# RWKV spiking block with a ternary feed-forward net: split last layer, work moved between ScalarE, VectorE and GpSimd, instruction orders laid anew

## What was changed

- Last layer: the plain float32 product with tokens on the partitions becomes `split_product` over the four blocks of W3, into a bank with channels on the partitions. Its input is split like that of the hidden layers (`high` on ScalarE, `low` on VectorE or GpSimd). ScalarE applies the output scale while it copies the result to SBUF (`output_scaled`), and TensorE turns it back to tokens (`turn_5`). The scaled copy of W3 is gone; W3 is split with the other weights at the start.
- Third norm: GpSimd's `norm_3` and `residual_3` become one VectorE pass `xres = x3 * rstd3 + xb`; the constant shift is kept apart and added in `norm_5`.
- First norm: VectorE's `norm_1` becomes a ScalarE activation with scale and bias.
- The first neuron's voltage scan reads PSUM instead of the SBUF copy.
- `bounds(0)` goes from VectorE to ScalarE, the `relu` of blocks 0 and 2 from ScalarE to VectorE. The low parts of layer 2 and 3 are shared out as VectorE 1, 3 and 1, 2, 3, GpSimd 0, 2 and 0.
- Orders: the gate and value products and `channel_v` of a group open the next turn instead of closing the present one, `turn_1` is one turn later, and the orders on all four engines differ; in the first turns the preparation of the weights sits in turn 1 for the most part.

```diff
 # TensorE
 def last_product(g):
-    after(pe, s_f0_lo, g.n + 1)
-    ...
-    pe.wait_ge(s_gelu[2], HB * g.n + HB)
-    for j in range(J):
-        for m in range(HB):
-            last = pe.matmul(p_turn[:, j * P:(j + 1) * P], hid[:, m, j * P:(j + 1) * P], w3[:, m],
-                             start=(m == 0), stop=(m == HB - 1))
-    last.then_inc(s_w3, 1)
+    after(pe, s_gelu[2], g.n, HB, 3)
+    ...
+    split_product(p_f[0][:, :], range(W3, W3 + HB), a_hi, a_lo, 3, g).then_inc(s_w3, 1)
+
+def turn_5(g):
+    pe.wait_ge(s_f_cm, g.n + 1)
+    ...
+    for j in range(J):
+        last = pe.transpose(p_turn[:, j * P:(j + 1) * P], f_cm[:, 0, j * P:(j + 1) * P], ident[:, :])
+    last.then_inc(s_turned[5], 1)
 # ScalarE
+def output_scaled(g):
+    act.wait_ge(s_w3, g.n + 1)
+    ...
+    act.activation(f_cm[:, 0], p_f[0][:, :], ACT.Copy, scale=col("w3_s")).then_inc(s_f_cm, 1)
+def norm_1(g):
+    ...
+    for j in range(J):
+        last = act.activation(n1[:, j], xa[:, g.par, j], ACT.Identity, bias=nmr1[:, j:j + 1],
+                              scale=rstd1[:, 1, j:j + 1])
+def bounds(g):
+    ...
+    act.activation(factors[:, 0], e[:, :, :], ACT.Relu).then_inc(s_bounds, 1)
 # VectorE
-def norm_1(g): ...
-    bounds(g, 0): dve.tensor_scalar(factors[:, 0], e[:, :, :], 0.0, None, ALU.max)
+def relu(g, m):          # blocks 0 and 2
+    ...
+    dve.tensor_scalar(kk[:, m], p_m[m % 2][:, :], 0.0, None, ALU.max).then_inc(s_relu[m], 1)
+def residual_3(g):
+    ...
+    for j in range(J):
+        last = dve.scalar_tensor_tensor(xres[:, g.par, j], x3[:, j], rstd3[:, j:j + 1], xb[:, g.par, j],
+                                        ALU.mult, ALU.add)
 def voltage(k, g):
-    dve.wait_ge(s_h_in[k], g.n + 1)
+    if k == 0:
+        dve.wait_ge(s_wo, g.n + 1)
+    else:
+        dve.wait_ge(s_h_in[k], g.n + 1)
     for b in range(NB):
-        last = dve.tensor_tensor_scan(volt[k][:, b], half_row[:, :], h_in[k][:, b], 0.0, ALU.mult, ALU.add)
+        fed = h_in[k][:, b] if k else p_k[:, b * T:(b + 1) * T]
+        last = dve.tensor_tensor_scan(volt[k][:, b], half_row[:, :], fed, 0.0, ALU.mult, ALU.add)
 # GpSimd
-def norm_3(g): centered(3, g, n3, x3, rstd3)
-def residual_3(g): pool.tensor_tensor(xres[:, g.par], xb[:, g.par], n3[:, :, :], ALU.add)
+def offset_1(g): nmr1 = neg_mean[1] * rstd1[:, 1]            # 128x4
+def offset_3(g): c3[:, g.par] = neg_mean[3] * rstd3          # 128x4
+def offset_5(g): shift5 = neg_mean[5] * rstd5 + c3[:, g.par] # 128x4, two steps
+def norm_5(g):
+    ...
+    for j in range(J):
+        last = pool.tensor_scalar(f_out[:, j], f_out[:, j], rstd5[:, j:j + 1], shift5[:, j:j + 1], ALU.mult, ALU.add)
 # order of TensorE in a turn, before -> after (g.n = group of that stage)
-to_gate 3, to_value 3, channel_v 3, out_product, hidden ..., turn_4, channel_k 1, 2, last_product,
-  to_gate 0, channel_v 0, channel_k 3, to_value 0, to_gate 1, channel_v 1, 2, to_value 1, to_gate 2, turn_1, to_value 2
+to_gate 0, channel_v 0, 1, to_value 0, to_gate 1, to_value 1, to_gate 2, channel_v 2, to_value 2, to_gate 3,
+  to_value 3, channel_v 3, out_product, turn_1, hidden ..., channel_k 1, 2, turn_4, last_product, channel_k 3, turn_5
```

More of the change, by code:

```diff
@@ L202, in build @@
         s_channel_in = sem("s_channel_in")
-        s_stage = [sem(f"s_stage{k}") for k in range(3)]
+        s_stage = [sem(f"s_stage{k}") for k in range(4)]
         s_pool_const = sem("s_pool_const")
@@ L207, in build @@
         s_vec = sem("s_vec")
-        s_hi_w = [sem(f"s_hi_w{k}") for k in range(3)]
-        s_lo_w = [sem(f"s_lo_w{k}") for k in range(3)]
-        s_rest = [sem(f"s_rest_w{k}") for k in range(3)]
+        s_hi_w = [sem(f"s_hi_w{k}") for k in range(4)]
+        s_lo_w = [sem(f"s_lo_w{k}") for k in range(4)]
+        s_rest = [sem(f"s_rest_w{k}") for k in range(4)]
         s_rest1 = sem("s_rest1")
@@ L219, in build @@
         s_x1 = sem("s_x1")
-        s_n = {n: sem(f"s_n{n}") for n in (1, 2, 3, 4, 5)}
-        s_turned = {n: sem(f"s_turned{n}") for n in (1, 2, 4)}
+        s_nmr1 = sem("s_nmr1")
+        s_c3 = sem("s_c3")
+        s_part5 = sem("s_part5")
+        s_shift5 = sem("s_shift5")
+        s_n = {n: sem(f"s_n{n}") for n in (1, 2, 4, 5)}
+        s_turned = {n: sem(f"s_turned{n}") for n in (1, 2, 4, 5)}
         s_z1 = sem("s_z1")
@@ L258, in build @@
         s_fk = sem("s_fk")
-        s_relu = sem("s_relu")
-        s_square = sem("s_square")
+        s_relu = [sem(f"s_relu{m}") for m in range(HB)]
+        s_square = [sem(f"s_square{m}") for m in range(HB)]
         s_fv = sem("s_fv")
@@ L270, in build @@
         s_gelu = {1: sem("s_gelu1"), 2: sem("s_gelu2")}
-        s_hi = {n: sem(f"s_hi{n}") for n in (1, 2)}
-        s_lo = {n: sem(f"s_lo{n}") for n in (1, 2)}
-        s_lo_pool = {n: sem(f"s_lo_pool{n}") for n in (1, 2)}
+        s_hi = {n: sem(f"s_hi{n}") for n in (1, 2, 3)}
+        s_lo = {n: [sem(f"s_lo{n}_{m}") for m in range(HB)] for n in (1, 2, 3)}
         s_w3 = sem("s_w3")
[L275 to L278, removed]
+        s_f_cm = sem("s_f_cm")
         s_f_out = sem("s_f_out")
@@ L291, in apart @@
             eng.sem_inc(s_apart, 1)
[L293 to L299, removed]
         def split_low(eng, layer, g, m):
@@ L312, in flat @@
             return t.rearrange("p b t -> p (b t)")
-        parts = [(kk, H1, HB * HB), (hid, H2, HB * HB), (gate, W1, 2 * HB)]
+        parts = [(kk, H1, HB * HB), (hid, H2, HB * HB), (gate, W1, 2 * HB), (f_cm, W3, HB)]
         def part(n):
@@ L492, in norm_0, with offset_1, offset_3, offset_5 @@
                 centered(1, g, x1[:, g.par], xa[:, g.par], rstd1[:, 0]).then_inc(s_x1, 1)
-            def norm_3(g):
-                wait(pool, s_xres, g.n)
-                centered(3, g, n3, x3, rstd3).then_inc(s_n[3], 1)
-            def norm_5(g):
[L499 to L505, removed]
+            def offset_1(g):
+                pool.wait_ge(s_neg_mean[1], g.n + 1)
+                pool.wait_ge(s_rstd[1], g.n + 1)
+                pool.tensor_tensor(nmr1[:, :], neg_mean[1][:, :], rstd1[:, 1], ALU.mult).then_inc(s_nmr1, 1)
+            def offset_3(g):
+                pool.wait_ge(s_neg_mean[3], g.n + 1)
+                pool.wait_ge(s_rstd[3], g.n + 1)
+                wait(pool, s_shift5, g.n - 1)
+                pool.tensor_tensor(c3[:, g.par], neg_mean[3][:, :], rstd3[:, :], ALU.mult).then_inc(s_c3, 1)
+            def offset_5(g):
+                pool.wait_ge(s_neg_mean[5], g.n + 1)
+                pool.wait_ge(s_rstd[5], g.n + 1)
+                wait(pool, s_n[5], g.n)
+                pool.tensor_tensor(shift5[:, :], neg_mean[5][:, :], rstd5[:, :], ALU.mult).then_inc(s_part5, 1)
+                pool.wait_ge(s_part5, g.n + 1)
+                pool.wait_ge(s_c3, g.n + 1)
+                pool.tensor_tensor(shift5[:, :], shift5[:, :], c3[:, g.par], ALU.add).then_inc(s_shift5, 1)
+            def norm_5(g):
+                pool.wait_ge(s_shift5, g.n + 1)
+                pool.wait_ge(s_rstd[5], g.n + 1)
+                apart(pool)
+                for j in range(J):
+                    last = pool.tensor_scalar(f_out[:, j], f_out[:, j], rstd5[:, j:j + 1], shift5[:, j:j + 1], ALU.mult,
+                                              ALU.add)
+                last.then_inc(s_n[5], 1)
             def residual_5(g):
@@ L521, in first_turn @@
                     rstd(1, g[0])
[L522 to L525, removed]
+                    offset_1(g[0])
                 if on[1]:
                     weighted_sum(g[1], 1)
+                    weighted_sum(g[1], 0)
+                if on[0]:
+                    shift_1(g[0])
+                if on[2]:
+                    neurons(1, g[2])
+                if on[1]:
+                    neurons(0, g[1])
+                    variance(2, g[1])
+                    rstd(2, g[1])
+                if on[2]:
+                    variance(3, g[2])
+                    rstd(3, g[2])
                 if on[0]:
@@ L530, in first_turn @@
                 if on[1]:
[L531 to L535, removed]
-            def turn(g, on):
[L539 to L553, removed]
+                    shift_2(g[1])
+            def turn(g, on):
                 if on[3]:
@@ L556, in turn @@
                     rstd(4, g[3])
+                if on[4]:
+                    low(3, g[4], 0)
+                if on[3]:
+                    offset_3(g[3])
                 if on[0]:
@@ L559, in turn, with last_turn @@
                     rstd(1, g[0])
+                    offset_1(g[0])
+                if on[1]:
+                    weighted_sum(g[1], 1)
+                    weighted_sum(g[1], 0)
+                if on[0]:
+                    norm_0(g[0])
+                if on[4]:
+                    variance(5, g[4])
+                    rstd(5, g[4])
+                    offset_5(g[4])
+                if on[3]:
+                    low(1, g[3], 1)
+                if on[4]:
+                    norm_5(g[4])
+                if on[0]:
```

(254 more changed lines are left out.)

453 lines of the change are left out of this document (185 added, 268 removed).

## The program it belongs to

```python
# x: (32, 256, 128) float32; lif, layer_norm, wkv run along the 256 time steps
x = x + _layernorm(_L0_attn_ref(_layernorm(x), ...))
x = x + _layernorm(_L0_ffn_ref(_layernorm(x), ...))

def _L0_attn_ref(x, ...):
    x = x + lif(time_mix(layer_norm(x, ln1_s, ln1_b), ...))      # Wk, Wv, Wr, Wo: 128x128
    x = x + lif(channel_mix(layer_norm(x, ln2_s, ln2_b), ...))   # fWk: 128x512, fWv: 512x128
    return x

def lif(x):            # per channel: v = v + (x_t - v) / 2; spike s = (v >= 1); v = v * (1 - s)
    ...

def _L0_ffn_ref(x, ...):          # ternary weights, a scale for each output
    h = silu(tlin(x, w1_w, w1_s)) * tlin(x, w2_w, w2_s)          # 128 -> 512
    h = gelu(tlin(h, h1_w, h1_s))                                # 512 -> 512
    h = gelu(tlin(h, h2_w, h2_s))                                # 512 -> 512
    return tlin(h, w3_w, w3_s)                                   # 512 -> 128
```

## The kernel as it stood

| | before |
|---|---|
| time, median of 3 runs | 709.31 us (706.81 to 709.71) |
| time of the profiled execution | 710.65 us |
| span of the profiled execution | 708.5 us |
| TensorE (PE) busy | 613.5 us, 87% |
| VectorE (DVE) busy | 566.3 us, 80% |
| ScalarE (ACT) busy | 482.4 us, 68% |
| GpSimd (POOL) busy | 438.4 us, 62% |
| mean granted TensorE clock | 0.949 of full speed |

### Its profile

One profiled execution on the slowest core, in us unless ns is written; L12 is line 12 of the kernel. 1 busy time (PEld: TensorE's weight loads), 2 busy tenths in 40 slices (PEclk: granted clock), 3 DMA queues, 4 the chain that ended last, 5 costly groups with the idle time before them and its releaser, 6 DMA issues. The chain is left out here.

```text
span 708.5 us, 10945 instructions
## 1 busy us (share of the span) xinstructions
PE 613.5 (87%) x2563; PEld 399.0 (56%) x2563; DVE 566.3 (80%) x1552; ACT 482.4 (68%) x718; POOL 438.4 (62%) x560
## 2 busy tenths in 40 slices
PE   1245589999999999999999999999999999999884
PEld 0012236666656566666666666656666666566753
DVE  3866779898989999998989898989889897936230
ACT  3636076877869595959687786959595968757261
POOL 4333454687877767676768677786767684635242
PEclk9758579999999999999999999999999999999897
DMA  7000000001010000001010101000000101000000
GB/s 271 23 8 16 1 15 17 16 15 31 16 31 17 30 16 12 18 15 30 15 30 15 30 15 30 15 30 16 17 15 1 30 1 31 16 0 16 1 15 16
DMA packets 26538, 16.82 MB, mean 24 GB/s; under 512 B 1152, under 2 KB 25728, under 8 KB 26240
## 3 DMA queue, kind: packets, MB, share of 16 engines
q1 hardware_dynamic: 26496, 16.34, 7.6%
HBM read 12.14 MB, written 4.19 MB: 23 GB/s over the span
## 5 line engine op out<-in xcount | busy, mean ns | idle before, releaser
L735 ACT ACTIVATE hid<-p_f,scale 128x512 f32<-128x512 f32 x128 | 86.6, 687 | 102.0 <-PE p_f L1634 101.7
L1634 PE MATMUL p_f<-b_lo,w_hi 128*128 128x512 f32 x256 | 114.0, 445 | 11.0 <-DVE b_lo L306 10.9
L1634 PE MATMUL p_f<-a_lo,w_hi 128*128 128x512 f32 x256 | 112.5, 440 | 2.8 <-DVE a_lo L306 1.0
L449 POOL TENSOR_TENSOR nd<-factors,pq 128x512 f32<-128x512 f32 x32 | 38.0, 1187 | 102.1 <-DVE pq L1065 102.1
L1634 PE MATMUL p_f<-a_hi,w_hi 128*128 128x512 f32 x256 | 101.0, 394 | 0.0
L1634 PE MATMUL p_f<-b_hi,w_hi 128*128 128x512 f32 x256 | 101.0, 394 | 0.0
L433 POOL TENSOR_TENSOR rstd<-var,minus_half 128x4 f32<-128x4 f32 x64 | 75.0, 1172 | 2.5
L1619 PE MATMUL p_m<-kk,mix 128*128 128x512 f32 x128 | 64.0, 602 | 9.5 <-issue 5.3
L1634 PEld LDWEIGHTS p_f<-b_lo,w_hi 128*128 128x128 f32 x256 | 48.1, 188 | 37.5 <-issue 25.7
L1792 PEld LDWEIGHTS p_turn<-w,hid 128*128 128x128 f32 x512 | 61.5, 200 | 12.3 <-DVE f_lo L1173 11.0
L1792 PE MATMUL p_turn<-w,hid 128*128 128x128 f32 x512 | 63.9, 285 | 2.3 <-DVE f_lo L1173 1.4
(11 more groups left out here) (135 smaller groups left out, 1506.8 us busy)
## 6 DMA issues: line engine op xcount, KB each, us to landing
xa<-in_x SPq DMA_DIRECT2D x16, 256.0 KB, 2.9
xb<-in_x SPq DMA_DIRECT2D x16, 256.0 KB, 2.9
out<-y_out SPq DMA_DIRECT2D x16, 256.0 KB, 3.0
kk<-in_ffn SPq DMA_DIRECT2D x1, 1024.0 KB, 7.1
hid<-in_ffn SPq DMA_DIRECT2D x1, 1024.0 KB, 9.6
mix<-in_mix SPq DMA_DIRECT2D x1, 512.0 KB, 6.5
gate<-in_ffn SPq DMA_DIRECT2D x1, 512.0 KB, 5.6
mix<-in_mix SPq DMA_DIRECT2D x1, 320.0 KB, 3.8
```

Of the source, the lines that this page charges most:

```text
L449: pool.tensor_tensor(nd[:, n], factors[:, 0], pq[:, n, :, 0:T], ALU.mult).then_inc(s_apq, 1)
L735: act.activation(hid[:, m], p_f[m % 2][:, :], ACT.Gelu, scale=scale[:, 1 + layer, m:m + 1]).then_inc(s_gelu[layer], 1)
L1634: last = pe.matmul(out_, w[:, b], x[:, k], start=(k == 0 and t == 0), stop=(k == n - 1 and t == len(terms) - 1))
```

## A guess before measuring

The prediction took TensorE to set the pace, with VectorE close behind: 709.3 us less 17.5 for TensorE's shorter work, with 2.5 given back as waits for VectorE, written as 694.5 us, range 680 to 713.

## Measured

The kernel now needs 2.4% less time.

| | before | after |
|---|---|---|
| time, median | 708.55 us (706.81 to 709.71, 4 runs) | 690.9 us (689.05 to 692.57, 4 runs) |
| ratio of the times, with its 95% interval | | 0.976 (0.9737 to 0.9782) |
| time and span of the profiled execution | 710.65 and 708.5 us | 692.57 and 690.4 us |
| TensorE, VectorE busy | 613.5, 566.3 us | 594.9, 591.0 us |
| ScalarE, GpSimd busy | 482.4, 438.4 us | 536.2, 445.8 us |

The account below looks back on a forecast made before the run.

Parts of the forecast that it names:

- TensorE as the pace, and the term of 1.1 us less work per group: Steady part: TensorE sets the pace; last layer's split products and transposes take 2.5 us instead of 3.6, saving 17 to 18 us.
- VectorE gains about 1.2 us per group and still fits: VectorE's steady turn: added low parts and relus, less savings, net +1.2 us on 36.5 of 40 busy, leaving about 2 us.
- A few tenths of TensorE's idle time recovered by the order: TensorE's order: separating the fourth turn from the gate products may recover a few tenths of 1.3 idle us.
- 2.5 us given back as waits for VectorE: TensorE in the steady part: VectorE's small slack returns part of TensorE's gain as waits, 2.5 us in the total.
- The rival, a turn 0.9 us longer because VectorE keeps its idle time: VectorE keeps 3.5 us idle per turn plus 1.2 us added work; time ends near 722 us; chance of slower 0.15.
- The sum: Whole kernel: 709.3 us less 17.5, with 2.5 given back, written as 694.5 us.

## Afterwards

### Why the prediction was right in its total, and where its steps missed

The main cause of the 17.6 us: TensorE sets the length of a turn (the time from one finished group of sequences to the next, 16 groups in all), and the last layer made of split float32r products takes less of it. The eight split matmuls and four transposes took 2.34 us where the 32 plain float32 passes took 3.59. With the last layer alone put back, the kernel took 713.1 us in place of 690.9; with only its product made in plain float32, and every other engine's work untouched, 711.3 us. In all, 1.14 us less work per turn makes 18 us over the 16 groups, and 0.49 us less idle time 8 us more; 9.5 us of it are lost again at the jumps of VectorE's loop.

- **TensorE as the pace, and the term of 1.1 us less work per group.** Right. The product and the transposes came to 1.25 us less; TensorE's whole work per turn fell from 36.85 to 35.71 us, by 1.14. When 1.5 us were added to the product, the turn grew by 1.48 us.
- **VectorE gains about 1.2 us per group and still fits.** Right, with less room than the 2 us that were forecast. Its work per turn went from 34.9 to 35.9 us (273.69 of 300 us in turns of 38.28, 293.81 of 300 in turns of 36.65), which leaves 0.8 us. The forecast had taken its slack from a stretch of 40 us, but the turn itself is shorter and became shorter still. The scan from PSUM took 1.26 us for the pair, where the old pair took 2.18. ScalarE's work grew from 28.9 to 32.0 us, by 3.1 where 3.5 were forecast, and fits.
- **A few tenths of TensorE's idle time recovered by the order.** Right in size: 1.43 us of idle time per turn became 0.94. It was not won where the prediction looked, at the transposes of the fourth norm (`turn_4`): the waits of the old trace that disappeared were those for the low parts of the second hidden layer (5.3 us in 300) and for the spikes (2.7 us), while TensorE now waits 1.0 us in 300 for the fourth norm. The shorter product isn't its source: with the product in plain float32 TensorE still idled only 0.97 us in a turn. Which of the new orders or moved passes it is was not tried. Work and idle time together made the turn 1.63 us shorter, 26 us over 16 groups, not 17.5.
- **2.5 us given back as waits for VectorE.** This step failed. In the steady turn VectorE gave nothing back: with its work cut by about 1.4 us the turn stayed at 36.6 us (36.5 before the cut). The time fell by 5 us with that cut, but at the start and in the turns after a standstill. The large loss was one that the prediction didn't have, 9.5 us, four times its 2.5. VectorE's loop grew from 290 to 311 instructions (counted in the built program, waits and the branch included), and at each of its three jumps back VectorE then stood still for 3.4 to 3.6 us while instructions were fetched anew (two instruction packets start inside each standstill), and TensorE waited up to 2.5 us for it each time. With VectorE's loop written out the kernel took 681.4 us: 9.5 us less. With 24 empty instructions in the same loop of the old kernel, that kernel took 716.2 in place of 708.4 us and showed the same three gaps.
- **The rival, a turn 0.9 us longer because VectorE keeps its idle time.** It didn't happen: VectorE's idle time per turn went from 3.4 to 0.8 us as its work grew. That time had been slack behind TensorE, and it is used up first; in the written-out form VectorE is 98% busy, and the cut of its work, made in the form with the loop, speaks against it as the pace. The rival's figure doesn't come out of its own terms either: idle time kept and 1.2 us added make a turn 1.2 us longer, not 0.9.
- **The sum.** 709.3 less 17.5, with 2.5 given back, is 694.3 us, not the 694.5 that was written; nothing hangs on the difference.

So the total was met by luck, because two missed terms nearly cancel: about 8 us more from the turns than forecast, and 7 us more lost (9.5 at the jumps, against 2.5). What the other parts of the change are worth without the new last layer stays open: with the last layer put back they left the kernel at 713.1 us, 4.9 us above the old one, and with one product of that kernel's TensorE order moved, at 744.3 us. Whether they would gain with orders made for them was not tried.

On the gaps, the Trainium skill, "Runtime: NRT & Kernel Launch", section "Instruction fetch mechanics", says that a taken branch whose target isn't in the current two-page window of the instruction memory forces a fetch of that page before execution can go on. The changed kernel agrees, with gaps of 3.35 to 3.61 us and 41 instruction packets against 25; the old kernel's VectorE also jumps back over 290 instructions and shows no gap, so by these traces its body stayed in reach.

### What to carry to other kernels

Price a change first on the engine that sets the turn, and find that engine by adding work to one engine alone, not by busy shares: TensorE at 97% and VectorE at 98% look alike, and only one of them moved the length of the steady turn. Then look at the length of a single turn across the steady part, not at its mean: turns of 36.5 and 39.6 us in alternation gave away a cost that the shares hid. In a loop written by hand, count the instructions of its body, and treat an order on one engine as valid only together with the orders on the others.

### What the runs showed of the hardware that was not expected

- A loop of 290 instructions on VectorE (and one of 305, in the kernel with the last layer put back) ran with no instruction packets (none from 280 to 480 us in either trace) and no gap at the jump; with 311 and 314 instructions each jump cost a gap of 3.2 to 3.6 us, and the three together made the kernel 7.8 us (314 instructions) and 9.5 us (311) slower. Straight code of the same engine ran without such gaps. Whether the limit is the length or also the place where the body begins was not tried.
- A product of 512 columns in plain float32 held TensorE for 0.86 us, two float32r products of the same size for 0.46 to 0.48 us, both at the full granted clock. The split form, with twice the products, is the cheaper one.
- The first neuron's pair of scans over SBUF took 2.18 us in the kernel before, and 1.26 us from PSUM in the changed one. The second neuron's pair, of the same shape and over SBUF, took 1.31 us just ahead of it in the kernel before. What stretched the one pair was not tried.
